# Graph attention: the large exponential waits for its shift alone, the row factors' exponential moves behind the positive parts

### Which function is being tuned?

```python
h = (x @ W).reshape(N, H, C)
alpha_s = jnp.einsum('nhc,hc->nh', h, a_src)
alpha_d = jnp.einsum('nhc,hc->nh', h, a_dst)
e = jax.nn.leaky_relu(alpha_s[src] + alpha_d[dst], NEG_SLOPE)
m = jax.ops.segment_max(e, dst, num_segments=N)
ex = jnp.exp(e - m[dst])
den = jax.ops.segment_sum(ex, dst, num_segments=N)
alpha = ex / (den[dst] + 1e-16)
msg = h[src] * alpha[:, :, None]
out = jax.ops.segment_sum(msg, dst, num_segments=N)
```

### What does the change do?

Before, ScalarE's exponential of the probabilities (128 x 896) waited for its shift and for the accumulation of the step before last (`done`), and the exponential of the row factors (128 x 2) came directly behind it. Now the large exponential waits for the shift alone; the row factors' exponential, with the wait for `done`, comes behind the positive parts. In the last steps of a layer, where no new group enters, the large exponential too comes behind the positive parts. VectorE waits, before it writes `fall`, until the row factors' exponential of two steps earlier has read it (`kept`).

```diff
@@ VectorE, running maximum of step k
                     dve.tensor_scalar(both[:, par, 1:2], neg[:, par, 1:2], cur[:, par, 1:2], None, ALU.mult).then_inc(s["high_ready"], 1)
+                    if not (isinstance(k, int) and k < 2):
+                        dve.wait_ge(s["kept"], k - 1)
                     dve.tensor_tensor(fall[:, par], neg[:, par], old, ALU.subtract).then_inc(s["fall_ready"], 1)
@@ ScalarE
                 def exponentials(k, par, at):
                     act.wait_ge(s["shift_ready"], k + 1)
+                    nc.scalar.activation(prob[:, par].rearrange("p j e -> p (j e)"), logit[:, par], ACT.Exp,
+                                         bias=shift[:, par:par + 1]).then_inc(s["p_ready"], 1)
+
+                def kept_shares(k, par, at):
                     if not (isinstance(k, int) and k < 2):
                         act.wait_ge(shared["done"], k - 1)
-                    nc.scalar.activation(prob[:, par].rearrange("p j e -> p (j e)"), logit[:, par], ACT.Exp,
-                                         bias=shift[:, par:par + 1]).then_inc(s["p_ready"], 1)
-                    nc.scalar.activation(keep[:, par], fall[:, par], ACT.Exp)
+                    nc.scalar.activation(keep[:, par], fall[:, par], ACT.Exp).then_inc(s["kept"], 1)
@@ ScalarE, one step
                     if live(3):
                         copy_probs(q - 3, (par - 3) % 2, at)
-                    if live(2):
+                    if live(2) and live(0):
                         exponentials(q - 2, (par - 2) % 2, at)
                     if live(1):
                         positives(q - 1, (par - 1) % 2, at)
+                    if live(2):
+                        if not live(0):
+                            exponentials(q - 2, (par - 2) % 2, at)
+                        kept_shares(q - 2, (par - 2) % 2, at)
                     if live(3):
                         parts(q - 3, (par - 3) % 2, at)
```

More of the change, by code:

```diff
@@ L1197, in gnn_kernel @@
             "ne_ready", "pen_ready", "a_ready", "t_ready", "both_ready", "alone_ready", "positive_ready", "max_ready", "neg_ready",
-            "high_ready", "fall_ready", "shift_ready", "saved", "rows_ready", "p_ready", "pt_ready", "pts_ready", "o_ready", "parted", "turned")}
+            "high_ready", "fall_ready", "shift_ready", "saved", "kept", "rows_ready", "p_ready", "pt_ready", "pts_ready", "o_ready", "parted", "turned")}
         def pair_of(row, column):
```

### Where does the old version spend its time?

How to read it: one execution, slowest core, us unless ns; L and a number is a source line. 1 busy time by engine, 2 the same in 40 slices (tenths; PEclk the granted TensorE clock), 3 DMA queues, 4 the chain that set the end, 5 groups by cost and what they waited for, 6 DMA issues and landing times. The chain is left out here.

```text
span 8430.5 us, 152972 instructions
## 1 busy us (share of the span) xinstructions
PE 5547.3 (66%) x27689; PEld 4872.8 (58%) x27689; DVE 4563.9 (54%) x12223; ACT 4314.6 (51%) x11102; POOL 6076.8 (72%) x6442
## 2 busy tenths in 40 slices
PE   6999997777556565556556666566565656556655
PEld 2488886666555555555545555555555555555554
DVE  7977765555544444444445444444454444444445
ACT  5755554444455555555545555555554555555555
POOL 3677777777577777777757777777766777777774
PEclk7555555555677777766777677777676676777676
DMA  5222222222222222222222222222212222222221
GB/s 162 66 50 50 50 49 47 48 47 46 43 44 44 44 44 44 44 44 44 43 45 44 44 44 44 44 44 44 44 36 53 44 44 44 44 44 44 44 44 38
DMA packets 310398, 406.65 MB, mean 48 GB/s; under 512 B 197003, under 2 KB 204624, under 8 KB 307864
## 3 DMA queue, kind: packets, MB, share of 16 engines
q0 software_dynamic: 205408, 335.63, 20.3%
q1 hardware_dynamic: 81056, 51.66, 2.3%
q10 hardware_dynamic: 23592, 16.47, 0.8%
HBM read 374.86 MB, written 25.85 MB: 48 GB/s over the span
## 5 line engine op out<-in xcount | busy, mean ns | idle before, releaser
L697 POOL DMA_INDIRECT store<-table_a,idx x4812 | 4544.2, 944 | 1618.8 <-issue 1450.3
L1372 PE MATMUL ps<-store,work 128*128 x9744 | 1737.2, 349 | 1262.0 <-ACT work L1304 1259.7
L1372 PEld LDWEIGHTS ps<-store,work 128*128 128x128 f32 x9744 | 1597.2, 255 | 1477.2 <-issue 1477.1
L860 POOL DMA_INDIRECT store<-table_m,idx x1607 | 1522.8, 948 | 612.9 <-issue 478.9
L1355 PE MATMUL ps<-ident,work 128*128 128x128 f32 x4872 | 1102.4, 397 | 1129.7 <-ACT work L1311 1128.5
L1311 ACT ACTIVATE work<-work,small 128x896 f32<-128x896 f32 x696 | 725.0, 1042 | 2008.3 <-DVE store L1229 1972.3
L1355 PEld LDWEIGHTS ps<-ident,work 128*128 128x128 f32 x4872 | 904.5, 212 | 1200.2 <-issue 1153.2
L1237 DVE CUSTOM_DVE_ANT_0 work<-work,ps 128x896 f32<-128x896 f32 x696 | 757.2, 1088 | 1181.3 <-issue 927.7
L1248 DVE SCALAR_TENSOR_TENSOR work<-dstf,store,select 128x224 f32 x696 | 314.4, 452 | 1599.1 <-SPq L653 1594.4
L1304 ACT ACTIVATE work<-ps 128x896 f32<-128x896 f32 x696 | 638.4, 917 | 888.3 <-issue 878.5
L1363 PE MATMUL ps<-ident,work 128*128 128x128 f32 x4872 | 1013.6, 374 | 100.2 <-DVE work L1258 100.2
(11 more groups left out here) (260 smaller groups left out, 5123.2 us busy)
## 6 DMA issues: line engine op xcount, KB each, us to landing
sp_tile<-table_a SPq DMA_DIRECT2D x4992, 0.4 KB
store<-table_a,idx POOLq DMA_INDIRECT x4812
store<-table_m,idx POOLq DMA_INDIRECT x1607
sp_tile<-table_m SPq DMA_DIRECT2D x1280, 0.4 KB
work<-edge_parts ACTq DMA_DIRECT2D x232, 45.5 KB
edge_parts<-store SPq DMA_DIRECT2D x6, 1617.0 KB, 12.0
work<-edge_parts SPq DMA_DIRECT2D x50, 192.0 KB
work<-table_b ACTq DMA_DIRECT2D x232, 12.0 KB
```

Source lines behind the costliest of these rows:

```text
L697: pool.indirect_dma_start(rows[:, k % RING, j, 0:width], None, table, bass.IndirectOffsetOnAxis(ap=idx[:, k // CHUNK, at:at + 1], axis=0)) ...
L860: pool.indirect_dma_start(store[:, (k * TPG + j) * D:(k * TPG + j + 1) * D], None, table_m, bass.IndirectOffsetOnAxis(ap=idx[:, k // CHUNK ...
L1372: last = pe.matmul(ps[:, 6, P * par:P * par + DX], probT[:, par, j, :], rows_of(at("slot", 3))[:, j, 0:DX], start=(j == 0), stop=(j == TPG ...
```

### How long did it take before?

| | |
|---|---|
| time, median of 3 | 8463.95 us (8449.87 to 8471.09) |
| the profiled execution's own time | 8432.3 us |
| its span | 8430.5 us |
| GpSimd (POOL) busy | 6076.8 us, 72% |
| TensorE (PE) busy | 5547.3 us, 66% |
| VectorE (DVE) busy | 4563.9 us, 54% |
| ScalarE (ACT) busy | 4314.6 us, 51% |
| mean granted clock of TensorE | 0.657 |

### What happened to the run time?

Change in run time: -0.38%.

The kernel took 8433.6 us (median of 5 runs, 8426.0 to 8436.1) where the kernel before took 8466.35 us (median of 5, 8449.87 to 8474.89): a ratio of 0.9962, 95% interval 0.9951 to 0.9973, or 33 us less.

The account below looks back on a forecast made before the run. It took GpSimd's 4812 indirect fetches, about 6000 us of the span, to set the pace in the attention layers. From 8464 us it took 20 for the mask wait and 3 for the drains: 8441 us, between 8416 and 8470.

Parts of the forecast that it names:

- GpSimd sets the pace, and ScalarE's 2008 us of idle time are slack: Attention layers: GpSimd's 4812 fetches take about 6000 us; ScalarE's 2008.3 us idle before its exponential lies in that slack.
- 20 us from the wait for the turned mask: GpSimd's first fetch of a step: 21 us of 98.5 us is real waiting for TensorE's mask, nearly all removed.
- The way: ScalarE finishes a step up to 2 us sooner, so TensorE's queue does: Attention steps: ScalarE ends up to 2 us sooner, and so do the weighted sums and turned probabilities ahead of the mask.
- VectorE's new wait costs nothing: VectorE in attention steps: its new wait is for an operation two steps old and costs nothing.
- 1 us for each layer's drain, 3 in all: Layer's end, without GpSimd: the accumulation releases the last exponentials; 1 us gained a layer, 3 in the sum.
- The way to a slower kernel: TensorE's clock falls, and the mask is turned later: TensorE: clock below 0.70, turns 1.70 us instead of 1.00, 254 fetches wait 0.15 us longer, 8502 us; slower 0.06.
- faster by over 0.3%: Whole kernel: the case of a time lower by more than 0.3%, chance 0.36.
- the likeliest case: Whole kernel: a time within 0.3% of that before, chance 0.58.

### Why was the prediction right, and where it was mis-sized?

The main cause of the measured outcome: GpSimd, which issues 4812 indirect fetches one after the other and sets the pace of the attention layers, is no longer held by TensorE's turned mask. GpSimd's idle time between its fetches fell by 24 us, beside 33 us measured (8466.35 to 8433.6 us, ratio 0.9962). What shows the cause is the kernel before with nothing changed but GpSimd's wait made one step looser: ratio 0.9959 (0.9945 to 0.9972), with ScalarE still idle for 2004.9 us ahead of its exponential. The split of the rest is less certain: it is read from one profiled execution of each kernel.

- **GpSimd sets the pace, and ScalarE's 2008 us of idle time are slack.** Held. ScalarE was idle for 2008.3 us ahead of the large exponential; now it is idle for 575.0 there and for 1337.2 ahead of the small one, 1912.2 in all. (TensorE was busy for 1183 of a layer's 1990 us before, 59% and not about half.) VectorE's wait for landed groups grew from 1594.4 to 1913.7 us: the faster pipeline waits for fetches instead. The Trainium skill, page "Perfetto Trace Analysis", section "Identifying Performance Opportunities", says to find the most contended engine by occupancy and then what its gaps wait for. The trace agrees: GpSimd led with 72% busy, and a wait that counts for 98.5 us in the list held most of the gain.
- **20 us from the wait for the turned mask.** Held, a little low. Each of the 254 waits holds 0.306 us that pass before any fetch; the excess over that was 21 us and is gone. (254 x 0.30 is 76 us and not the 77 us that the prediction has; 254 x 0.306 is 78, and the excess is 21 us in any case.) All of GpSimd's idle time between fetches, less the pauses at the starts of the layers, fell by 24.3 us.
- **The way: ScalarE finishes a step up to 2 us sooner, so TensorE's queue does.** Held. From a group's first operation on VectorE to ScalarE's copy of the next pair it took 7.39 us before and 5.49 after, the turned mask was ready 5.61 us after that first operation and now 3.70 (5.49 and 4.47 in a pair's second step), and TensorE now stands ready for the mask in 522 steps, where it did in 12. Between ScalarE's last operation of a pair and that copy stand some 2.5 us marked "issue" before (2.50) and after (2.55), so the copy moves as that last operation does, and this one no longer trails the large exponential and the positive parts.
- **VectorE's new wait costs nothing.** The trace bears it out: none of VectorE's recorded waits after is for the small exponential. It was not tried alone.
- **1 us for each layer's drain, 3 in all.** This is the term that was mis-sized. GpSimd's two pauses between layers and the tail from its last fetch on came down by 12.1 us (192.8 to 180.7) in the profiled executions. I had counted only the last exponential. But once the last group of a layer has landed, the steps that are left run at the pipeline's own rate and not at GpSimd's, and there each exponential stood in the loop. In the last layer before, the last two steps that begin on VectorE began at 8354.10 and 8359.64, 5.5 us apart; after, at 8359.77 and 8364.51, 4.7 apart. That distance was 4.7 us in all three kernels in which the large exponential waits for its shift alone while groups enter, and 5.5 and 5.6 us in the two others. At 0.8 us for each of three layers that is 2.4 of the 6.0 us that came without the drain's own part of the change. The last exponentials before waited 1.05, 0.36 and 1.18 us for the accumulation (the timeline before, from the last fetch on):

```profile
8349.61 0.94 POOL L697 DMA_INDIRECT store<-table_a,idx  x1 [0.30 <-issue]
...
8354.10 0.45 DVE L1248 SCALAR_TENSOR_TENSOR work<-dstf,store,select 128x224 f32 x1 [3.12 <-SPq L653]
...
8359.64 0.45 DVE L1248 SCALAR_TENSOR_TENSOR work<-dstf,store,select 128x224 f32 x1
...
8360.85 1.04 ACT L1311 ACTIVATE work<-work,small 128x896 f32<-128x896 f32 x1 [1.05 <-DVE store L1229]
...
8366.27 1.04 ACT L1311 ACTIVATE work<-work,small 128x896 f32<-128x896 f32 x1 [0.36 <-DVE store L1229]
...
8371.30 1.04 ACT L1311 ACTIVATE work<-work,small 128x896 f32<-128x896 f32 x1 [1.18 <-DVE store L1229]
```

  After, only the first of the three waited, for its shift:

```profile
8359.77 0.45 DVE L1248 SCALAR_TENSOR_TENSOR work<-dstf,store,select 128x224 f32 x1 [2.77 <-SPq L653]
...
8364.34 1.04 ACT L1311 ACTIVATE work<-work,small 128x896 f32<-128x896 f32 x1 [0.69 <-DVE small L1272]
8364.51 0.45 DVE L1248 SCALAR_TENSOR_TENSOR work<-dstf,store,select 128x224 f32 x1
...
8369.92 1.04 ACT L1311 ACTIVATE work<-work,small 128x896 f32<-128x896 f32 x1
...
8373.02 1.03 ACT L1311 ACTIVATE work<-work,small 128x896 f32<-128x896 f32 x1
```

  From the start of the last fetch to the last accumulation it took 29.6 us before and 24.9 after. A part of that difference is TensorE's clock: the last weighted sums took 3.13 us before and 1.80 after. With the looser wait and ScalarE's order as before they took 1.80 us too, and the stretch took 28.2, so 3.3 us at most are left in this layer (one of its earlier weighted sums still took 2.82 us). With the change confined to the steps in which groups enter, pauses and tail were already 6.0 us shorter; confined to the steps in which none enters, 4.3; with the exponential ahead of the positive parts in the drain too, 10.5. The timed runs don't confirm this gain: the change in the drain alone has a ratio of 0.9993 (0.9984 to 1.0002), and the looser wait reached 0.9959 with pauses and tail of 194.4 us, 1.6 more than before.
- **The way to a slower kernel: TensorE's clock falls, and the mask is turned later.** The granted clock in a layer fell from 0.70 to 0.68 and over the span from 0.657 to 0.639, so the direction was as feared. It cost nothing that shows: no wait of GpSimd for the mask is longer than 0.3 us. In the pair of steps looked at, its weighted sums took 3.31 us, the longer of their two durations, before and after.

The sum was 23 us and the kernel gained 33; with the drains at 12 and the small idle at 24 the account comes to 36, inside the 23 to 41 us of the ratio's interval. The kernel became 0.38% faster; "faster by over 0.3%" had a chance of 0.36, and the likeliest case that I gave, 0.58, was within 0.3%.

The timed ratios alone don't rank the whole change (0.9962), the part without the drain (0.9957) and the other order in the drain (0.9950); their intervals overlap. That the drain's own part of the change is worth some 6 us (186.8 against 180.7 us of pauses and tail) rests on one profiled execution of each.

### What carries over to other kernels?

A large idle total ahead of an instruction says nothing of its worth: take the engine with the tightest queue, subtract the time that passes ahead of each of its instructions in any case, and look at what remains. If that engine waits for a pacing signal only by a fraction of a microsecond, look first whether the signal can be taken from one step earlier: in this kernel one line with two constants gave, within the noise, as much as the reordering (0.9959 and 0.9962). And count, for the end of a stage, every step that runs at the pipeline's own rate, not only the last one.

### What did the runs show of the hardware that was not expected?

- An indirect fetch of 128 rows of the same kind took 944 ns in the mean in four profiled executions and 947 in two, one of them with the change and one without (the kernel before with the looser wait). Over 4812 fetches that is 12 us, a third of the effect that was sought. The two variants of the change in which it acts in the steady steps had 944, so the change is not its cause; what is stays open.
- The first fetch of the attention layers started between 2202.8 and 2228.8 us in six executions whose code ahead of it does the same. Part of it is TensorE's clock. In the windows from 2150 to 2200 us the granted clock was 0.77 before and 0.50 after (columns: stretch, its length, busy us of PE, PEld, DVE, ACT, POOL, granted clock, DMA share, GB/s):

```profile
2150.00:2200.00 50.00, 35.42 (x249) 32.85 (x249) 39.26 (x196) 33.17 (x85) 8.99 (x16) 0.77 0.20 55
```

```profile
2150.00:2200.00 50.00, 38.47 (x184) 37.61 (x185) 33.11 (x137) 26.49 (x66) 7.24 (x12) 0.50 0.07 16
```

  0.50 is the lower of the two levels, 1.2 GHz. The same products (8 matmuls of `XH`) took 1.04 us there before and 1.88 us after, with GpSimd's memsets spaced 2.2 and 4.2 us apart. The index load ahead of the very first fetch differed too, 104.8 against 112.4 us.
- The bar of an indirect fetch is not its data. The Trainium skill, page "Perfetto Trace Analysis", section "Summary: the profiler window per engine type", says that such a bar ends when the descriptors are written. The trace agrees: the last fetch of the kernel before ended at 8350.5 us, and VectorE's first operation on its rows started at 8354.10, 3.6 us later, released by SyncE's report that the rows had landed (line 653). The 3.6 us hold that report too.
